# Pool's partial-context sums half a step later, and the FFN weights' split on seven other half steps

## Chip, core and metric

One core of a Trainium2 chip runs the whole program. The metric is device time in microseconds (us); the kernel before has a median of 628.89 us in three runs.

## What is computed

A pre-norm attention layer on 2048 nodes with 256 features, eight heads of 32, an adjacency matrix as mask, and a feed-forward network (FFN) behind it. Cut to what matters:

```python
h  = maximum(layernorm(x), 0)
hs = layer_norm(h) * ln1_scale + ln1_bias          # sources
ht = layer_norm(h_target) * ln1_scale + ln1_bias   # targets
q, k, v = (ht @ Wq + bq) / sqrt(32), hs @ Wk + bk, hs @ Wv + bv
logits = where(adj != 0, q @ k.T, -1e30)           # per head, 2048 x 2048
ctx  = softmax(logits) @ v
ht = layer_norm(ht + ctx @ Wo + bo) * ln2_scale + ln2_bias
out = x + ht + gelu(ht @ W1) @ W2
```

## The kernel before

After a start of about 60 us (norms, projections, keys stacked in SBUF) comes the attention loop, up to about 508 us, and then the output projection, the second norm and the FFN in four groups of 512 rows.

**The loop.** It runs over eight pairs, a pair being 256 target rows, two in each of four trips. Within a pair it runs over eight heads, and for each head over two blocks of 128 rows: sixteen half steps, numbered 0 to 15 (`j` in Pool's body). In a half step TensorE (PE) makes two scores of 128 x 1024 (`scores`, L1456), VectorE (DVE) adds the mask to each and takes its minimum (`masked_min`, L1180), GpSimd (Pool) joins the two minima of a row (`minrow`, L813), and ScalarE (ACT) takes the exp of 128 x 2048 (`exps`, L929). PE then turns the exponentials (`turn_probs`, L1495), DVE and ACT copy them out of PSUM (L1160, L943), and PE multiplies them with the values (`context`, L1512) two heads later. A head's scores are negated, so that the minimum stands for the maximum.

**The context's way.** A head's product comes as four parts on four groups of partitions. DVE copies it to `cpart` (`copy_context`, L1190) in odd half steps, and SyncE (SP) stores it (`store_part`, L521). After four heads SP waits for the stores and gathers the parts side by side (`gather`, L536); Pool waits for the gather and adds them in three additions (`add_parts`, L788 and L791); SP stores the sum (`store_sum`, L546), in its queue two context stores behind. There are two sums for each pair: that of heads 4 to 7 in half step 4 of the next pair, that of heads 0 to 3 in half step 12 of its own. `GATHER_AT` says in which half step of eight, and `SUM_LAG` how many half steps a sum stands behind its first head.

**Pool's queue.** Pool works in the order in which its instructions stand. In each half step it does the `minrow` first; then the sum, where one is due; then, in the half steps of `CONVERT_AT`, two sixteenths of the next pair's mask from int32 to float (`convert`, L736). In the last pair there is no next mask. There Pool splits the FFN's two weights into a high and a low part, 32 pieces (`split_weights`, L763 high, L768 low), four in each of the half steps 4 to 11, and then multiplies the context of the first two groups of rows by the reciprocals of the softmax sums (`normalise`, L748, four pieces for each group) in the half steps 13 and 14.

**Behind the loop.** PE's `project_out(0)` (L1593) waits for `normalise(0)`, and `project_out(1)` for `normalise(1)`; DVE centres the targets' rows (`centre`, L1213), adds the bias (L1280), and goes through the second norm (L1288 to L1317) with two small steps on Pool (L840, L843).

Of the kernel before, what the change touches and what calls it, by code (L numbers as in the profile page):

```python
# [56 lines left out]
VECTOR_FULLS = (0, 3, 4)  # L57
SCALAR_FULLS = (1, 2, 5, 6, 7)
PV_LAG = 2
GATHER_AT = 4  # L60
SUM_LAG = 2 * HG + GATHER_AT
DEN_STEP = 3
TURN_STEP = 5
# [9 lines left out]
def program(nc, x, adj, nodemask, h_target, ln1_scale, ln1_bias, Wq, bq, Wk, bk, Wv, bv, Wo, bo,  # L73
            ln2_scale, ln2_bias, W1, W2, out):
    with ExitStack() as ctx:
# [271 lines left out]

        STEPS = [("t", 0)] + [("s", g) for g in range(NG)] + [("t", g) for g in range(1, NG)]
        SOURCES = [k for k, (kind, _) in enumerate(STEPS) if kind == "s"]
        TARGETS = [k for k, (kind, _) in enumerate(STEPS) if kind == "t"]  # L350
        LAST_SOURCE = SOURCES[-1]

# [335 lines left out]
        def _(pool):  # L688
# [10 lines left out]

            PIECES = 16  # L700

            CONVERT_AT = (6, 7, 8, 9, 10, 11, 13, 14)
            step = [0]

            def small(ins):
# [24 lines left out]
            def convert(b, k, s, count):  # L730

                w = 2 * N // PIECES
                a = mask[:, b, :, :].rearrange("p a n -> p (a n)")[:, k * w:(k + 1) * w]
                pool.wait_ge(s, count)
                pool.nop(nofuse=True)
                pool.tensor_scalar(a, a.bitcast(I32), 0.0, NEG, ALU.is_equal, ALU.mult).then_inc(s_m, 1)  # L736

            WPIECES, SPLITS, SPLIT_FROM = 8, 4, 4
            NORM_FROM = 13

            def normalise(g):

                w = DC * GT // NORM_PIECES
                pool.wait_ge(s_cin[g], 16)
                pool.wait_ge(s_rsp[g], 16 * H)
                for k in range(NORM_PIECES):
                    c, at = k * w // GT, slice(k * w % GT, k * w % GT + w)
                    pool.tensor_tensor(cins[g][:, c, at], cins[g][:, c, at], rsps[g][:, c, at],  # L748
                                       ALU.mult).then_inc(s_cn, 1)

            def split_weights(j, low, k):


                w = N // WPIECES
                at = slice(k * w, (k + 1) * w)
                hi, lo = ((w1h, w1l), (w2h, w2l))[j]
                s, loaded = ((s_w1s, s_w1l), (s_w2s, s_w2l))[j]
                done = (NPAIR - 1) * PCH
                if not low:
                    if k == 0:  # L760
                        pool.wait_ge(loaded, 16)
                        pool.wait_ge(s_qk, done + (j and UCH * (W2H_HEAD + 1)))
                    pool.tensor_copy(hi[:, at], w12[:, j, at]).then_inc(s, 1)  # L763
                else:
                    if k == 0:
                        pool.wait_ge(s_qk, done + UCH * ((W1L_HEAD, W2L_HEAD)[j] + 1))
                        pool.wait_ge(s, WPIECES)
                    pool.tensor_tensor(lo[:, at], w12[:, j, at], hi[:, at].bitcast(F32), ALU.subtract).then_inc(s, 1)  # L768
# [14 lines left out]
            def add_parts(v):  # L783


                pool.wait_ge(s_gat, 16 * HG * (v + 1))
                for r in range(0, HG, 2):
                    pool.tensor_tensor(gathered[:, r, :], gathered[:, r, :], gathered[:, r + 1, :],  # L788
                                       ALU.add).then_inc(s_half, 1)
                pool.wait_ge(s_half, HG // 2 * (v + 1))  # L790
                pool.tensor_tensor(gathered[:, 0, :], gathered[:, 0, :], gathered[:, 2, :], ALU.add).then_inc(s_sumc, 1)  # L791
# [11 lines left out]
            def body(i, last):  # L803
                for t in range(BCH // 2):
                    p, j = t // (PCH // 2), t % (PCH // 2)

                    pp = (p - 1) % 2
                    fresh = not (last and p == 1)
                    pool.wait_ge(s_mx, i * BCH + 2 * t + 2)
                    if t >= MR // 2 or not (isinstance(i, int) and i == 0):  # L810
                        pool.wait_ge(s_exp, i * (BCH // 2) + t - MR // 2 + 1)
                    pool.nop(nofuse=True)
                    pool.tensor_scalar(minrow[:, t % (MR // 2):t % (MR // 2) + 1],  # L813
                                       minhalf[:, 2 * t % MR:2 * t % MR + 1],
                                       minhalf[:, (2 * t + 1) % MR:(2 * t + 1) % MR + 1], None,
                                       ALU.min).then_inc(s_nm, 1)
                    if t % H == GATHER_AT and i * BCH // 2 + t >= SUM_LAG:
                        add_parts((i * BCH // 2 + t - SUM_LAG) // H)
                    if fresh and j in CONVERT_AT:

                        load = 16 * (i + 2) if p == 1 else 16 * (i + 1)
                        for k in (2 * CONVERT_AT.index(j), 2 * CONVERT_AT.index(j) + 1):
                            convert(pp, k, (s_adj0, s_adj1)[pp], load)
                    if last and p == 1 and j >= SPLIT_FROM:
                        for n in range(SPLITS * (j - SPLIT_FROM), SPLITS * (j - SPLIT_FROM + 1)):
                            if n < 4 * WPIECES:
                                split_weights(n // (2 * WPIECES), n // WPIECES % 2, n % WPIECES)
                    if last and p == 1 and NORM_FROM <= j < NORM_FROM + 2:
                        normalise(j - NORM_FROM)

            body(0, False)
            for i in range(1, TRIPS - 1):
                body(i, False)
            body(TRIPS - 1, True)


# [862 lines left out]
```

## Time and profile before

| | us |
|---|---|
| median of three runs | 628.89 (628.63 to 631.01) |
| the profiled execution's own time | 628.11 |
| its span | 626.0 |
| PE matmul busy | 600.6 (96%) |
| DVE busy | 560.5 (90%) |
| ACT busy | 504.7 (81%) |
| Pool busy | 265.1 (42%) |

Busy time is a sum over the span. An engine that is busy for 96% is not so evenly; what holds it in the rest of the time is told by the waits: who waited for whom, with the total in us, the number of times, and the longest. The timeline lists instructions with start, duration, engine, line, output and inputs, and in square brackets how long the engine sat idle before, and what ended that. The clock column is the share of full speed that TensorE was granted.

### The profile page before, as it was taken

The numbers are of one execution on the slowest core, as the hardware profiler recorded it, in microseconds if no ns is written. First come the engines' busy times: TensorE is split into PE (matmuls) and PEld (weight loads), VectorE is DVE, ScalarE is ACT, GpSimd is POOL, SyncE is SP. The second block draws the span as 40 slices with busy tenths as digits, with TensorE's granted clock in tenths as the row PEclk, the third lists the DMA queues.
The fourth block names the chain that finished last, engine by engine and source line by source line (L and its number), as shares of the span: only waits on it lengthen the run. The fifth ranks groups of instructions, "written<-read, shape, count | busy, mean of one in ns | idle before, by whom it ended". The sixth has DMA issues, their size and how long they took to land.

```text
span 626.0 us, 19336 instructions
## 1 busy us (share of the span) xinstructions
PE 600.6 (96%) x7593; PEld 412.5 (66%) x7593; DVE 560.5 (90%) x1110; ACT 504.7 (81%) x743; POOL 265.1 (42%) x412
## 2 busy tenths in 40 slices
PE   4999899999999999899999999999997999999998
PEld 3565466666666666566666666666664667988788
DVE  6997899999999999999999999999996997675833
ACT  3666699999999998999999999999987987252541
POOL 3487036527605642671565277056417731311100
PEclk9999999999999999999999999999998999999999
DMA  8988851540281154018215401821563133052021
GB/s 292 371 191 186 284 175 52 176 114 28 70 227 54 54 177 111 28 53 237 61 53 173 115 28 61 229 61 53 181 226 94 53 107 99 9 168 68 2 67 35
DMA packets 57795, 75.50 MB, mean 121 GB/s; under 512 B 5198, under 2 KB 49131, under 8 KB 55531
## 3 DMA queue, kind: packets, MB, share of 16 engines
q1 hardware_dynamic: 57706, 74.29, 39.5%
q8 instruction: 60, 0.98, 0.7%
q14 instruction: 29, 0.23, 0.1%
HBM read 51.13 MB, written 16.84 MB: 109 GB/s over the span
## 4 chain that ended last, share of the span: by engine, by line
PE 48%; DVE 25%; ACT 8%; DMA 6%; issue 6%; POOL 3%; SPq 2%; DVEq 0%; POOLq 0%; ACTq 0%
DVE prob L1180 14%; PE score L1456 10%; DVE probT L1160 6%; ACT prob L929 5%; PE pv L1495 5%; PE trA L1512 4%; PE trA L1495 4%; PE pv L1512 4%; DMA gathered<-cparts_scr 3%; ACT probT L943 3%; DMA cparts_scr<-cpart 3%; PE score L1593 2%; PE score L1407 1%; PE trA L1619 1%; PE trB L1619 1%
## 5 line engine op out<-in xcount | busy, mean ns | idle before, releaser
L1180 DVE CUSTOM_DVE_ANT_0 prob<-score,mask 128x1024 f32<-128x1024 f32 x256 | 311.0, 1215 | 6.1 <-issue 3.1
L929 ACT ACTIVATE prob<-prob,minrow 128x2048 f32<-128x2048 f32 x128 | 256.0, 2000 | 7.3 <-POOL minrow L813 7.3
L1456 PE MATMUL score<-kst,qst 128*128 128x512 f32 x512 | 173.3, 440 | 1.8 <-DVE minhalf L1180 1.0
L736 POOL TENSOR_SCALAR mask<-mask 128x256 f32<-128x256 int32 x112 | 121.1, 1082 | 9.0
L813 POOL TENSOR_SCALAR minrow<-minhalf 128x1 f32<-128x1 f32 x128 | 37.2, 291 | 187.7 <-DVE minhalf L1180 183.8
L1456 PEld LDWEIGHTS score<-kst,qst 128*128 128x128 f32 x512 | 79.8, 189 | 45.8 <-issue 27.6
L1495 PE MATMUL trA<-ident,prob 64*128 64x64 f32 x1024 | 89.0, 227 | 6.5 <-ACT probT L943 5.7
L1495 PEld LDWEIGHTS trA<-ident,prob 64*128 64x128 f32 x1024 | 73.3, 138 | 33.2 <-ACT probT L943 11.3
L1495 PEld LDWEIGHTS pv<-ident,prob 64*128 64x128 f32 x1024 | 73.2, 138 | 27.5 <-DVE probT L1160 11.3
L1495 PE MATMUL pv<-ident,prob 64*128 64x64 f32 x1024 | 88.8, 227 | 1.9 <-ACT probT L943 1.0
L1495 PE MATMUL trB<-ident,prob 64*128 64x64 f32 x1024 | 89.1, 227 | 0.3 <-issue 0.3
L1495 PE MATMUL trC<-ident,prob 64*128 64x64 f32 x1024 | 89.1, 227 | 0.0
L1495 PEld LDWEIGHTS trB<-ident,prob 64*128 64x128 f32 x1024 | 73.3, 138 | 0.0
L1495 PEld LDWEIGHTS trC<-ident,prob 64*128 64x128 f32 x1024 | 73.3, 138 | 0.0
L943 ACT ACTIVATE probT<-trC 128x512 f32<-128x512 f32 x96 | 57.5, 599 | 9.9 <-PE trC L1495 8.6
L943 ACT ACTIVATE probT<-trB 128x512 f32<-128x512 f32 x96 | 57.6, 600 | 8.5 <-PE trB L1495 8.3
L1512 PE MATMUL trA<-probT,vals 128*32 128x256 f32 x1024 | 61.9, 382 | 0.8 <-ACT probT L943 0.8
L1512 PE MATMUL pv<-probT,vals 128*32 128x256 f32 x1024 | 61.9, 382 | 0.0
L1512 PEld LDWEIGHTS trA<-probT,vals 128*32 128x32 f32 x1024 | 30.2, 109 | 28.5 <-DVE probT L1160 8.7
L1512 PEld LDWEIGHTS pv<-probT,vals 128*32 128x32 f32 x1024 | 30.0, 109 | 28.2 <-DVE probT L1160 10.2
L1160 DVE COPY probT<-trA 128x512 f32<-128x512 f32 x63 | 43.2, 685 | 4.7 <-PE trA L1495 4.6
L1160 DVE COPY probT<-pv 128x512 f32<-128x512 f32 x63 | 43.2, 686 | 0.0
(167 smaller groups left out, 959.7 us busy)
## 6 DMA issues: line engine op xcount, KB each, us to landing
mask<-in_adj SPq DMA_DIRECT2D x8, 2048.0 KB, 9.9
cparts_scr<-cpart SPq DMA_DIRECT2D x64, 128.0 KB, 1.9
gathered<-cparts_scr SPq DMA_DIRECT2D x64, 128.0 KB, 2.8
qst<-parts_scr SPq DMA_DIRECT2D x28, 256.0 KB, 10.3
kst<-qst SPq DMA_DIRECT2D x48, 128.0 KB, 2.4
parts_scr<-mask SPq DMA_DIRECT2D x6, 512.0 KB, 6.1
ctx_scr<-gathered SPq DMA_DIRECT2D x16, 128.0 KB, 2.0
mask<-in_L_gnn_W SPq DMA_DIRECT2D x2, 1024.0 KB, 6.6
```

What stands on the lines that cost most here:

```text
L736: pool.tensor_scalar(a, a.bitcast(I32), 0.0, NEG, ALU.is_equal, ALU.mult).then_inc(s_m, 1)
L813: pool.tensor_scalar(minrow[:, t % (MR // 2):t % (MR // 2) + 1], minhalf[:, 2 * t % MR:2 * t % MR + 1], minhalf[:, (2 * t + 1) % MR:(2 * t ...
L929: act.activation(a, a, ACT.Exp, bias=minrow[:, t % (MR // 2):t % (MR // 2) + 1], scale=-1.0, accum_out=denrow[:, p % 2, c, h:h + 1]).then_ ...
L943: act.activation(half_of_turned(u, j), turned_bank(u, j), ACT.Copy).then_inc(s_evA, 1)
L1160: dve.tensor_copy(half_of_turned(u, j), turned_bank(u, j)).then_inc(s_evD, 1)
L1180: dve.tensor_tensor_reduce(out=prob[:, PLACE[t % PR], half * CH:(half + 1) * CH], in0=score[n % 2][:], in1=mask[:, p % 2, c, half * CH:(ha ...
L1407: mm = pe.matmul(projection(k, m), w[:, c, m * P:(m + 1) * P], turned(k)[:, c, :], start=(c == 0), stop=(c == DC - 1))
L1456: mm = pe.matmul(score[n % 2][:, k * GT:(k + 1) * GT], qst[:, p % 2, h, c * P:(c + 1) * P], kst[:, h, at:at + GT], start=True, stop=True)
L1495: mm = pe.transpose(place[half][:, b * HALF:(b + 1) * HALF], prob[rows_of, PLACE[t % PR], col:col + P], ident[rows_of, rows_of])
L1512: mm = pe.matmul(dst[HD * j:HD * (j + 1), 0:PAIR], vals[:, sblk, h * HD:(h + 1) * HD], probT[:, u % 2, sblk, :], start=(k == 0), stop=(k = ...
L1593: mm = pe.matmul(bank[j // 2][:, D * (j % 2):D * (j % 2) + D], cins[g][:, c, j * P:(j + 1) * P], wo[:, c, :], start=(c == 0), stop=(c == D ...
L1619: pe.matmul(dst, wh, ah, start=first, stop=False)
```

## The change

The partial-context sums move by half a step, from the half steps 4 and 12 of a pair to 5 and 13; the pair of mask conversions that stood in half step 13 moves to 12. In the last pair the 32 pieces of the weights' split move from four in each of the half steps 4 to 11 to the half steps 6 to 12, in numbers that differ, and the two `normalise` from 13 and 14 to 14 and 15, now ahead of the split in the program's text, though no half step has both.

```diff
@@ -57,7 +57,7 @@
 VECTOR_FULLS = (0, 3, 4)
 SCALAR_FULLS = (1, 2, 5, 6, 7)
 PV_LAG = 2
-GATHER_AT = 4
+GATHER_AT = 5
 SUM_LAG = 2 * HG + GATHER_AT
 DEN_STEP = 3
 TURN_STEP = 5
@@ -699,7 +699,7 @@
 
             PIECES = 16
 
-            CONVERT_AT = (6, 7, 8, 9, 10, 11, 13, 14)
+            CONVERT_AT = (6, 7, 8, 9, 10, 11, 12, 14)
             step = [0]
 
             def small(ins):
@@ -735,8 +735,10 @@
                 pool.nop(nofuse=True)
                 pool.tensor_scalar(a, a.bitcast(I32), 0.0, NEG, ALU.is_equal, ALU.mult).then_inc(s_m, 1)
 
-            WPIECES, SPLITS, SPLIT_FROM = 8, 4, 4
-            NORM_FROM = 13
+            WPIECES = 8
+
+            SPLITS_AT = {6: 5, 7: 5, 8: 3, 9: 3, 10: 8, 11: 4, 12: 4}
+            NORM_AT = (14, 15)
 
             def normalise(g):
 
@@ -821,12 +823,12 @@
                         load = 16 * (i + 2) if p == 1 else 16 * (i + 1)
                         for k in (2 * CONVERT_AT.index(j), 2 * CONVERT_AT.index(j) + 1):
                             convert(pp, k, (s_adj0, s_adj1)[pp], load)
-                    if last and p == 1 and j >= SPLIT_FROM:
-                        for n in range(SPLITS * (j - SPLIT_FROM), SPLITS * (j - SPLIT_FROM + 1)):
-                            if n < 4 * WPIECES:
-                                split_weights(n // (2 * WPIECES), n // WPIECES % 2, n % WPIECES)
-                    if last and p == 1 and NORM_FROM <= j < NORM_FROM + 2:
-                        normalise(j - NORM_FROM)
+                    if last and p == 1 and j in NORM_AT:
+                        normalise(NORM_AT.index(j))
+                    if last and p == 1 and j in SPLITS_AT:
+                        from_n = sum(c for at, c in SPLITS_AT.items() if at < j)
+                        for n in range(from_n, from_n + SPLITS_AT[j]):
+                            split_weights(n // (2 * WPIECES), n // WPIECES % 2, n % WPIECES)
 
             body(0, False)
             for i in range(1, TRIPS - 1):
```

## Rows read from the trace of the kernel before

**Rows 1.** Waits of ACT (60 to 515 us) and Pool: total us, times, longest

```profile
ACT prob L929 <- POOL minrow L813: 7.3, 5, 4.4
POOL gathered L788 <- DMA gathered<-cparts_scr: 34.7, 15, 5.4
```

**Rows 2.** Pairs 1 to 7: stretch, length, busy PE/PEld/DVE/ACT/POOL (instructions), clock, DMA, GB/s

```profile
120.74:174.99 54.25, 54.17 (x844) 35.33 (x838) 54.23 (x99) 52.05 (x73) 26.26 (x38) 1.00 0.36 105
174.99:229.56 54.57, 54.16 (x842) 35.30 (x834) 54.30 (x99) 52.14 (x73) 26.28 (x39) 1.00 0.34 101
229.56:285.60 56.04, 54.24 (x842) 35.16 (x834) 54.60 (x99) 52.27 (x73) 26.26 (x38) 1.00 0.35 101
285.60:339.87 54.27, 54.19 (x842) 35.35 (x838) 54.25 (x99) 52.15 (x73) 26.27 (x38) 1.00 0.35 104
339.87:394.64 54.77, 54.24 (x842) 35.42 (x838) 54.40 (x99) 52.15 (x73) 26.28 (x38) 1.00 0.35 104
394.64:449.21 54.57, 54.17 (x842) 35.33 (x834) 54.28 (x99) 52.15 (x73) 26.26 (x38) 1.00 0.36 105
449.21:505.23 56.02, 52.02 (x786) 33.85 (x775) 51.10 (x93) 49.01 (x69) 30.69 (x62) 0.97 0.43 138
```

**Rows 3.** Timeline of Pool, last pair, from half step 3: start, duration, instruction

```profile
459.19 0.28 POOL L813 TENSOR_SCALAR minrow<-minhalf 128x1 f32<-128x1 f32 x1 [2.69 <-DVE minhalf L1180]
462.73 0.28 POOL L813 TENSOR_SCALAR minrow<-minhalf 128x1 f32<-128x1 f32 x1 [3.26 <-DVE minhalf L1180]
468.38 1.42 POOL L788 TENSOR_TENSOR gathered<-gathered 128x256 f32<-128x256 f32 x2 [5.36 <-DMA gathered<-cparts_scr]
...
470.56 1.45 POOL L763 CAST qst<-mask 128x256 fp32r<-128x256 f32 x4
471.98 0.30 POOL L813 TENSOR_SCALAR minrow<-minhalf 128x1 f32<-128x1 f32 x1
```

**Rows 4.** Timeline of ACT: the exps of half steps 3, 4 and 5

```profile
461.14 2.00 ACT L929 ACTIVATE prob<-prob,minrow 128x2048 f32<-128x2048 f32 x1
...
463.60 2.00 ACT L929 ACTIVATE prob<-prob,minrow 128x2048 f32<-128x2048 f32 x1
...
472.31 2.00 ACT L929 ACTIVATE prob<-prob,minrow 128x2048 f32<-128x2048 f32 x1 [4.40 <-POOL minrow L813]
```

**Rows 5.** Timeline of DVE: last minima of half steps 5 and 6, next stall

```profile
464.53 1.21 DVE L1180 CUSTOM_DVE_ANT_0 prob<-score,mask 128x1024 f32<-128x1024 f32 x1
...
468.01 1.21 DVE L1180 CUSTOM_DVE_ANT_0 prob<-score,mask 128x1024 f32<-128x1024 f32 x1
...
475.68 0.69 DVE L1160 COPY probT<-trA 128x512 f32<-128x512 f32 x1 [3.19 <-PE trA L1495]
```

**Rows 6.** Busy time of one stretch after the stall, columns as in rows 2

```profile
475.00:480.00 5.00, 5.00 (x69) 3.97 (x70) 2.63 (x5) 3.85 (x7) 4.70 (x8) 0.66 0.50 138
```

**Rows 7.** Timeline of Pool, half step 4 of pair 3

```profile
247.59 1.44 POOL L788 TENSOR_TENSOR gathered<-gathered 128x256 f32<-128x256 f32 x2 [4.24 <-DMA gathered<-cparts_scr]
```

**Rows 8.** Groups by line: count, busy us, mean ns, idle before

```profile
L736 POOL TENSOR_SCALAR mask<-mask 128x256 f32<-128x256 int32 x112 | 121.1, 1082 | 9.0
...
L768 POOL TENSOR_TENSOR kst<-mask,kst 128x256 fp32r<-128x256 f32 x8 | 5.6, 735 | 0.0
```

**Rows 9.** Timeline of Pool: the second group's normalise

```profile
502.20 2.83 POOL L748 TENSOR_TENSOR cin<-cin,kst 128x256 f32<-128x256 f32 x4
```

**Rows 10.** Timeline of PE: start of both output projections

```profile
504.71 3.72 PE L1593 MATMUL score<-wo,cin 128*128 128x256 f32 x16
...
513.40 1.78 PE L1593 MATMUL score<-wo,cin 128*128 128x256 f32 x7
```

**Rows 11.** Timeline of DVE and Pool behind the loop

```profile
505.55 1.67 DVE L1213 SCALAR_TENSOR_TENSOR htin<-htin,mv_t,s_row 128x256 f32<-128x256 f32 x4
...
512.54 1.67 DVE L1310 SCALAR_TENSOR_TENSOR mask<-mask,mv,rows 128x256 f32<-128x256 f32 x4
...
513.21 1.12 POOL L843 TENSOR_TENSOR rstd<-vareps,half_neg 128x4 f32<-128x4 f32 x1
```

## Prediction

> **What bounds the kernel now.** I read the waits first, then the loop cut at its pairs, then the timeline of the worst place on one engine after another. Words used below: a pair is 256 target rows; it has sixteen half steps (0 to 15), one for each row block that is exponentiated. In a half step DVE makes two masked minima, Pool joins them into `minrow` (L813), ACT starts the exp (L929). Pool's queue is in order, so whatever Pool does after one `minrow` stands ahead of the next.
>
> ACT waited five times for a `minrow`, 7.3 us in all and 4.4 at the longest; Pool waited fifteen times, 34.7 us in all, for gathered context parts [rows 1]. So a late gather holds Pool, and five times that reached ACT. What it cost is read from the length of the pairs, cut at the first `minrow` of each [rows 2]: pairs 1 and 4 take 54.25 and 54.27, and pairs 2, 3, 5 and 6 take 54.57, 56.04, 54.77 and 54.57. In the floor pairs PE is busy for 54.17 of 54.25 and DVE for 54.23: there the loop runs at the pace of these two, and nothing on Pool can shorten it. The last pair, read over fifteen of its half steps (0 to 15), takes 56.02, and its clock column is 0.97 where the others have 1.00.
>
> The last pair's excess is seen on Pool [rows 3]. The `minrow` of half step 4 starts at 462.73; then Pool idles 5.36 until the gather lands at 468.38; the sum ends with the start of the next work at 470.56; four pieces of the weights' split (L763) follow in the same half step; and the `minrow` of half step 5 starts at 471.98. Its minima were ready at 464.53 + 1.21 = 465.74 [rows 5]. ACT idles 4.40 before that exp [rows 4], DVE then 3.19 for PE's transposes [rows 5], and from 475 to 480 the granted clock is 0.66, so about two thirds of that stretch went by at the lower of the clock's two levels, 1.2 GHz [rows 6]. Pair 3 has the same picture without the split: the gather ends a wait of 4.24 at 247.59 [rows 7].
>
> **What could come back.** Loop: the six pairs sum to 328.47; six at 54.25 are 325.50; the difference is 2.97. ACT's waits other than the 4.40 make 2.9 [rows 1], which agrees; pair 5's 0.52 is more than a wait of a few tenths explains, so I take 2.7 as Pool's. Last pair: fifteen half steps at the floor are 54.26 less one half step from odd to even, which is 3.54 (459.19 to 462.73 [rows 3]), or 50.72; so 5.30 are lost, and I take 5.25. Together 7.95 is the most that the change can win.
>
> **The sum one half step on.** Seven sums move from half step 4 to 5, eight from 12 to 13 (one more, after the loop, stays). From even to odd, minima are 3.21 apart (462.53, the `minrow`'s start [rows 3] less the 0.20 by which it trails, to 465.74 [rows 5]); from odd to even 3.48 (465.74 to 469.22 [rows 5]). A sum takes 2.2 (468.38 to 470.56 [rows 3]), and a `minrow` with its start 0.5.
> - Where the exp can wait: the `minrow` of odd half step 3 ended at 459.47 and its exp began at 461.14, 1.67 later; that of even half step 4 ended at 463.01 and its exp began at 463.60, 0.59 later [rows 3, 4]. This speaks against the move: the sum now stands ahead of the even ones, with the smaller slack.
> - What Pool can wait for a gather, counted from the end of the even `minrow`: before, 3.21 - 0.5 - 2.2 + 1.67 = 2.2 us; after, 3.21 + 3.48 - 0.5 - 2.2 + 0.59 = 4.6. The landing itself should not move, since SP issues stores and gathers after DVE's copies, not after the sum.
> - Pair 3's 4.24 lies within 4.6, so its exp isn't late; the shorter waits neither. All 2.7 come back. The last pair's 5.36 lies 0.8 beyond.
>
> The queues it is moved past: on SP, `store_sum` of the odd sums stands behind the context store of half step 7, that of the even sums behind half step 15, each two half steps behind the sum's new place; so SP waits no longer than now, and no store or gather is late. The two converts of half step 13 go to 12, where the sum stood: 2 x 1.08 = 2.16 [rows 8] in 3.21 less 0.5 = 2.7, as in half steps 6, 8 and 10. Nothing for both; if the cover failed, each microsecond over would push an odd exp only after 1.67.
>
> **The last pair.** The gather lands at 468.38 as before. Half step 5's `minrow` now starts at 465.94 and its exp when ACT is free, at 467.8. The sum ends at 470.56; half step 6's `minrow`, ready at 469.22, starts then and ends at 470.85. ACT, having done the exp of half step 5 (2.2) and one copy (0.5), would want it at 470.5. So 0.4 of ACT's 4.40 are left. Bounds on the path: 0, because PE needs this exp only after another two scores, and 0.5 if all passes on; I take 0.2. PE then doesn't idle for long, and the stretch at 0.66 should be gone, with its share of the 5.25.
>
> The splits: 32 pieces as before, on half steps 6 to 12 as 5, 5, 3, 3, 8, 4, 4. A high piece costs 0.36 (1.45 for four [rows 3]), a low one 0.735 [rows 8]. Half step by half step: 1.8; 2.6 (three high, two low); 2.2; 2.2; 2.9; 2.9; 2.9. The room is 2.7 after even and 3.0 after odd half steps: 10 and 12 run 0.2 over, ahead of odd exps, which have 1.67. Cost nothing, between 0 and 0.2. Their users are PE's FFN matmuls, after 520; the splits end near 493 in the old trace's time.
>
> **The end.** `normalise` of groups 0 and 1 moves from half steps 13 and 14 to 14 and 15. The second one now ends at 502.20 + 2.83 = 505.03 [rows 9]; that becomes the end of the first. PE starts `project_out(0)`, which waits for it, at 504.71 [rows 10]: 0.3 late, and 0.35 with the release. PE is what the chain of waits follows here, so I let all of it through: +0.35 (from 0 to 0.5). Group 1's would end near 508.5; PE wants it at 513.40 [rows 10]. It covers itself by 4.9 us.
>
> It now runs beside DVE's centring (L1213, four instructions, 1.67 from 505.55 [rows 11]), where Pool was idle. The nearest rows are L1310 of the same form, which took 1.67 for four too, beside Pool's L843 [rows 11]; so I charge nothing. The Trainium skill, page "SBUF — State Buffer", section "SBUF: two separate sides", says that a DVE instruction with two SBUF inputs and a GpSimd one that reads SBUF take an exclusive lock on a shared port pair, and the other waits; L1310's unchanged 1.67 does not show a price on DVE's side, though Pool's work there is tiny. By that rule the end would cost what the second rival has.
>
> **Sum.** The profiled execution took 628.11, of which 626.0 is span. 626.0 - 2.7 - 5.25 + 0.2 + 0.35 = 618.6, so 620.7 for such an execution. The median of the runs stands 0.78 above it, at 628.89; the same 7.4 off gives **621.5**.
>
> **Rivals.**
> 1. Forecast, 621.5: chance 0.74.
> 2. DVE and Pool take turns at the end. Four Pool pieces (2.83 [rows 9]) between DVE's four: centring ends at 510.0 instead of 507.2; about 0.6 is DVE's own wait on PE and 0.6 is room before PE's next transposes, so 1.6 to 2.2 reach PE: 623.5. For: both read two SBUF tensors, and Pool's pieces are large. Against: L1310. Chance 0.10.
> 3. The stall only moves. Half step 6's exp is the tight one; if the 0.4 grows to 1.5 there (a gather landing a microsecond later) and PE's idling again brings the lower clock, half of the last pair's loss stays: 2.6 more, 624.1. For: the landing depends on a full DMA queue. Against: 4.6 of room everywhere else. Chance 0.08.
> 4. Slower: the sum stands ahead of even exps, with 0.59 of slack. From a landing 4.6 us after the even `minrow` each microsecond counts, and a PE left idle loses clock. If all seven gathers at the pairs' start landed as late as the last pair's (5.36), each would lose 0.8 and perhaps as much again at the low clock, 1.5 x 7 = 10.5 against the 7.95 lost now, plus 0.35: 631.8. It would need the change to delay the gathers, by SP standing at `store_sum`; it has two half steps of room. Chance 0.03.
> 5. It does not do what it says: the waits end on Pool in the profile, but PE and DVE find the same time lost elsewhere; 628.9, chance 0.05.
>
> **Range and chances.** 0.5% is 3.1 us, about what a measurement of this kernel can tell from no change. Low end: all 7.95 won and nothing paid is 620.9, and the runs of before lie from 628.63 to 631.01, so 619.5. High end takes in rivals 2 and 3: 625.0. Faster by over 0.5% are cases 1 to 3, less a little for a mix of them: 0.89. Within: 0.07. Slower: 0.04.
>
> **What would show it.** The pairs 1 to 6 all at 54.2 to 54.4; ACT's waits on `minrow` down from 7.3 to under 1; the last pair's fifteen half steps near 51, its clock 1.00; `project_out(0)` starting on the end of `normalise` (a wait of PE on Pool of 0.3); the centring at 1.67 beside Pool. Wrong if a `minrow` of half step 6 or 14 holds ACT in several pairs, or if gathers land later than before.

## The result

The changed kernel takes 621.38 us (median of four runs, 620.91 to 621.68), the kernel before 629.15 us with one more run on the same chip; the ratio is 0.9856, with a 95% interval from 0.9834 to 0.9879. The profiled execution took 621.68 us, its span is 619.6 us, 6.4 less than the 626.0 of before. Line numbers from L740 on are two higher than before.

The waits of ACT in the loop and of Pool, as in rows 1; the columns are total us, times, longest:

```profile
ACT prob L931 <- POOL minrow L815: 1.5, 1, 1.5
...
POOL gathered L790 <- DMA gathered<-cparts_scr: 3.1, 1, 3.1
```

Five waits of ACT for a `minrow` became one, fifteen waits of Pool for a gather became one. Busy time of the pairs 1 to 7, cut as in rows 2, and from the last `minrow` to the end:

```profile
120.96:175.14 54.18, 54.12 (x842) 35.37 (x838) 54.18 (x99) 52.04 (x73) 26.13 (x38) 1.00 0.36 105
175.14:229.30 54.16, 54.08 (x842) 35.18 (x834) 54.16 (x99) 52.09 (x73) 26.13 (x38) 1.00 0.34 102
229.30:283.42 54.12, 54.10 (x842) 35.25 (x834) 54.12 (x99) 52.05 (x73) 26.18 (x38) 1.00 0.37 104
283.42:337.60 54.18, 54.14 (x842) 35.21 (x835) 54.18 (x99) 52.09 (x73) 26.16 (x38) 1.00 0.35 105
337.60:392.05 54.45, 54.26 (x842) 35.35 (x838) 54.31 (x99) 52.04 (x73) 26.16 (x39) 1.00 0.35 103
392.05:446.18 54.13, 54.10 (x842) 35.22 (x834) 54.13 (x99) 52.07 (x73) 26.21 (x38) 1.00 0.37 106
446.18:498.25 52.07, 50.22 (x785) 32.60 (x773) 50.81 (x93) 48.89 (x69) 27.90 (x57) 1.00 0.45 149
498.25:619.58 121.33, 115.95 (x834) 99.22 (x834) 78.06 (x187) 55.25 (x104) 18.01 (x24) 1.00 0.23 70
```

The pairs 1 to 6 sum to 325.22 instead of 328.47 [rows 2], the last pair's fifteen half steps take 52.07 instead of 56.02, and the end 121.33 instead of 626.0 - 505.23 = 120.8; the rest, 0.2, stands ahead of pair 1. So -3.25, -3.95, +0.55 and +0.2 make the 6.4.

What is left in the last pair is seen on Pool's timeline, where rows 3 stood before, and on ACT's, where rows 4 stood:

```profile
459.68 0.28 POOL L815 TENSOR_SCALAR minrow<-minhalf 128x1 f32<-128x1 f32 x1 [3.26 <-DVE minhalf L1182]
462.90 0.28 POOL L815 TENSOR_SCALAR minrow<-minhalf 128x1 f32<-128x1 f32 x1 [2.93 <-DVE minhalf L1182]
466.27 1.43 POOL L790 TENSOR_TENSOR gathered<-gathered 128x256 f32<-128x256 f32 x2 [3.10 <-DMA gathered<-cparts_scr]
467.78 0.73 POOL L793 TENSOR_TENSOR gathered<-gathered 128x256 f32<-128x256 f32 x1
468.49 0.28 POOL L815 TENSOR_SCALAR minrow<-minhalf 128x1 f32<-128x1 f32 x1
468.71 1.79 POOL L765 CAST qst<-mask 128x256 fp32r<-128x256 f32 x5
```

```profile
468.80 2.01 ACT L931 ACTIVATE prob<-prob,minrow 128x2048 f32<-128x2048 f32 x1 [1.47 <-POOL minrow L815]
```

The `minrow` of half step 5 goes out at once; the sum behind it waits 3.10 for the gather, and half step 6's exp is 1.47 late. The gather landed 6.59 us after the start of half step 4's `minrow` (459.68 to 466.27), where it was 5.65 before [rows 3].

The end, on PE, Pool and DVE, where rows 9 to 11 stood:

```profile
498.23 1.97 PE L1595 MATMUL score<-wo,cin 128*128 128x256 f32 x8 [0.42 <-POOL cin L750]
```

```profile
498.49 3.34 POOL L750 TENSOR_TENSOR cin<-cin,kst 128x256 f32<-128x256 f32 x4
```

```profile
498.57 3.54 DVE L1215 SCALAR_TENSOR_TENSOR htin<-htin,mv_t,s_row 128x256 f32<-128x256 f32 x4
```

`project_out(0)` waits 0.42 for `normalise(0)`, as worked out. But the centring takes 3.54 instead of 1.67 [rows 11], beside Pool's four multiplications, which take 3.34 instead of 2.83 [rows 9].

### The profile page after: what moved, and what is told of

Its sections match the earlier page's. It is cut to its first block, busy times and chain, and to the rows that moved or that the text cites. A ratio compares the mean times of both kernels' runs of the same rounds, so it can differ in the third digit from the quotient of the medians.

```text
span 619.6 us, 19336 instructions
## 1 busy us (share of the span) xinstructions
PE 599.1 (97%) x7593; PEld 411.6 (66%) x7593; DVE 561.0 (91%) x1110; ACT 504.0 (81%) x743; POOL 264.7 (43%) x412
## 4 chain that ended last, share of the span: by engine, by line
PE 80%; DVE 8%; ACT 4%; DMA 3%; issue 2%; POOL 2%; SPq 1%; DVEq 0%; POOLq 0%; ACTq 0%
PE score L1458 21%; PE trA L1497 10%; PE pv L1497 9%; PE trA L1514 8%; PE pv L1514 8%; DVE prob L1182 3%; PE score L1595 2%; ACT prob L931 2%; PE score L1409 1%; PE trA L1621 1%; DVE probT L1162 1%; PE trB L1623 1%; PE trA L1623 1%; PE trB L1621 1%; PE trA L1622 1%
```

## The experiments

Theory: ACT is late where the `minrow` stands in Pool's queue behind a sum whose gather is late; the two parts of the change and the gather's landing each have their own share. Rivals: the gain is the split's alone; the last pair's gather is late for another reason than the loads ahead of it; the slow centring comes from the order behind the loop and not from Pool.

**The two parts, each alone.** First the sums without the split:

```diff
-GATHER_AT = 4
+GATHER_AT = 5
-CONVERT_AT = (6, 7, 8, 9, 10, 11, 13, 14)
+CONVERT_AT = (6, 7, 8, 9, 10, 11, 12, 14)
```

> Only the sums and the one convert move (half steps 5 and 13); the split stays at four pieces in each of the half steps 4 to 11 and the two normalise stay in 13 and 14. Theory (the loop's loss was the sum's wait ahead of the next minrow): pairs 1 to 6 take 54.1 to 54.5 each, as with the whole change, 3.2 us less than before in all. In the last pair half step 5 has the late sum and then four pieces (1.45), so half step 6's exp is late by 2.5 to 3.5 us, with a low clock behind it, and half step 13 has sum and normalise (5.0), which makes an exp about 1.5 late; the last pair's fifteen half steps take 55 to 57. No price at the end: project_out(0) does not wait for Pool and the centring takes 1.67. Time: 3 us under the kernel before, so 625 to 627. Rival (the gain is the last pair's alone): 628 to 629.5 with pairs as before.

Measured: 624.5 us, ratio 0.9911 (0.9885 to 0.9938), the runs spread from 622.62 to 626.93. That is a little less time than expected. Then, on the changed kernel, the second part without the first:

```diff
-GATHER_AT = 5
+GATHER_AT = 4
-CONVERT_AT = (6, 7, 8, 9, 10, 11, 12, 14)
+CONVERT_AT = (6, 7, 8, 9, 10, 11, 13, 14)
-SPLITS_AT = {6: 5, 7: 5, 8: 3, 9: 3, 10: 8, 11: 4, 12: 4}
+SPLITS_AT = {6: 5, 7: 5, 8: 3, 9: 3, 10: 8, 11: 4, 13: 4}
```

> Only the last pair's split and normalise move; sums stay in half steps 4 and 12, the convert in 13. The split's last four pieces stand in 13 instead of 12, since 12 keeps its sum. Theory: pairs 1 to 6 lose 2.5 to 3.5 us over six times 54.2, as before. In the last pair the sum in half step 4 still waits for the gather (5.4), but half step 5's minrow no longer stands behind the four pieces (1.45): ACT's 4.4 falls to about 3, the fifteen half steps take 53.5 to 55. At the end project_out(0) waits 0.3 to 0.5 for normalise and the centring takes 3.5. Time 1 to 2 us under before: 627 to 628. Rival (the split was the last pair's whole loss): the fifteen half steps take 51 to 52, 624 to 625.

Measured: 628.97 us, ratio 1.0003 (0.9985 to 1.0021), where 1 to 2 us less were expected: no gain that can be told. Pairs 1 to 6 in one stretch, and the last pair's fifteen half steps, of the sums alone:

```profile
120.86:445.85 324.99, 324.66 (x5012) 211.48 (x5008) 324.99 (x589) 312.36 (x433) 156.97 (x228) 1.00 0.36 104
445.85:503.69 57.84, 53.62 (x794) 35.42 (x783) 52.68 (x95) 49.75 (x70) 30.71 (x62) 0.97 0.42 137
```

and of the split alone:

```profile
120.86:449.42 328.56, 325.16 (x5012) 211.81 (x5008) 326.41 (x589) 312.80 (x433) 157.25 (x228) 1.00 0.35 103
449.42:507.04 57.62, 51.84 (x785) 33.66 (x773) 51.12 (x93) 48.98 (x69) 27.86 (x57) 0.94 0.41 134
```

The loop's share, 3.5 us, is the sums' alone. In the last pair neither part helps by itself. With the sums alone the last `minrow` itself waits in Pool's queue, behind the second `normalise`, so the two lines are better compared from the pair's start to the end of the span: 177.4 with the sums alone, 178.9 with the split alone, 176.8 before, 173.4 with both. So both executions are slower there than before. The reason stands on Pool's timeline of the split alone:

```profile
462.92 0.28 POOL L815 TENSOR_SCALAR minrow<-minhalf 128x1 f32<-128x1 f32 x1 [3.25 <-DVE minhalf L1182]
471.41 1.40 POOL L790 TENSOR_TENSOR gathered<-gathered 128x256 f32<-128x256 f32 x2 [8.21 <-DMA gathered<-cparts_scr]
```

The gather landed 8.49 after half step 4's `minrow`, where the expectation had 5.4. So in this execution the miss is that of the landing: the split's worth of 1.45 was eaten by a gather almost 3 us later. Its nine other runs have no profile, so whether that holds for the median is not shown.

With the sums alone the gather was as late, 8.36 after the same `minrow`; four pieces of the split stand behind its sum, and half step 6's exp waits 3.88. Half step 13 has a sum and a `normalise`, and half step 14's exp waits 1.11. Its centring took longer too, though only the second half of Pool's second `normalise` (500.72 to 503.70) runs beside it:

```profile
502.32 2.46 DVE L1213 SCALAR_TENSOR_TENSOR htin<-htin,mv_t,s_row 128x256 f32<-128x256 f32 x4
```

By the medians the sums alone win 4.2 us (from 628.66), the second part alone nothing, and both together 7.8 and 7.3 in their two measurements: beside the moved sums the second part is worth about 3 us. How these divide among the split's place, the `normalise`'s and the landing was not separated.

**The late gather.** In the last pair SP's queue has eleven loads of weights, contexts, targets and rows ahead of the two context stores and the gather. On the changed kernel the stores and the gather were put behind the first two loads, ahead of the other nine (eight, the expectations say):

```diff
-            def load_ahead():
+            def load_ahead(first_gather):
...
+                first_gather()
                 for g in range(NG - 1):
                     load_context(g)
...
-            load_ahead()
-            first_stores(i, 1, False)
+            def first_gather():
+                store_part(i, H - 2)
+                store_part(i, H - 1)
+                gather(i, DC - 1)
+            load_ahead(first_gather)
+            first_stores(i, 1, False, True)   # without these three
```

> The changed kernel; in the last pair SP issues the two context stores and the gather of the pair before right behind the loads of W1 and W2, ahead of the other eight loads (three contexts, norm rows, targets, Wo), instead of behind all of them. Theory (the last pair's gather is late because these loads fill the DMA engines): the gather lands by half step 4's minrow or within 3 us of it, Pool's sum in half step 5 does not wait, ACT's wait of 1.5 in half step 6 is gone, the fifteen half steps take 50.6 to 51 instead of 52.1: 1 to 1.4 us less, 620.0 to 620.7. Rival (the lateness is that of the store itself at a pair's start, where queries and adjacency also load): the gather still lands after half step 5's minrow and the pair stays at 52. A price could come if the eight loads, issued later, land after normalise or the centring wants them.

Measured: 620.05 us, ratio 0.9857 (0.9825 to 0.9889). Pool and the fifteen half steps:

```profile
459.66 0.28 POOL L822 TENSOR_SCALAR minrow<-minhalf 128x1 f32<-128x1 f32 x1 [3.25 <-DVE minhalf L1189]
462.88 0.28 POOL L822 TENSOR_SCALAR minrow<-minhalf 128x1 f32<-128x1 f32 x1 [2.93 <-DVE minhalf L1189]
463.12 1.43 POOL L797 TENSOR_TENSOR gathered<-gathered 128x256 f32<-128x256 f32 x2
```

```profile
446.16:496.80 50.64, 50.19 (x785) 32.56 (x773) 50.64 (x93) 48.91 (x69) 28.02 (x58) 1.00 0.49 153
```

The sum no longer waits, ACT waits for no `minrow` at all, and the fifteen half steps take 50.64. The same edit on the kernel before, and on the split alone:

> The kernel before, with only the last pair's stores and gather issued ahead of the eight loads. Theory (in the last pair a landing later than 2.6 us after the start of half step 4's minrow reaches ACT one to one, and the four pieces of the split add their 1.45): the gather lands 2 to 3 us after it, ACT waits 0.5 to 2.0 in half step 5 instead of 4.4, the fifteen half steps take 51.5 to 53, the pairs 1 to 6 stay at 327.5 to 329: 625 to 627. Rival (the split alone makes the last pair's loss): ACT's wait stays above 3.5 and the time near 628.5.

Measured: 623.33 us, ratio 0.9902 (0.987 to 0.9934), below what was expected. The order of SP's queue by itself is worth 5.2 us to the kernel before (628.56 beside it): ACT's 4.40 shrink to 0.64 with the split where it was.

> The split and normalise moved as in the run of that part alone (last four pieces in half step 13), and the gather ahead of the loads; sums in half steps 4 and 12. Theory: with the late gather gone the split's move shows its own worth: ACT waits 0 to 0.6 in half step 5, the fifteen half steps take 50.7 to 51.5, 1 to 1.5 us less than the kernel before with the same order of loads, given back by 0.5 at the end; pairs 1 to 6 at 327.5 to 329. Time 624.5 to 626. Rival (the split's place is worth nothing): the same fifteen half steps as the kernel before with that order.

Measured: 623.92 us, ratio 0.9915 (0.9888 to 0.9943): less than expected, and no better than without the split's move. ACT waits 0.51 in half step 5 and the fifteen half steps take 51.35, against 0.64 and 51.26. Here the rival held for the time: the 1.45 is worth something only as far as the gather is late; in this profile the gather was 1.3 later than in the other one (sum's start at 465.93 against 464.74, both from a `minrow` at 462.8 or 462.9), and the end costs its 0.5.

Put together, the lateness of the sum (its start less the start of half step 4's `minrow`, on Pool's timeline) gives ACT's wait:

| kernel | sum's start | pieces between | ACT's wait | what was free |
|---|---|---|---|---|
| before | 5.65 | 1.45 | 4.40 | 2.70 |
| before, gather first | 1.88 | 1.45 | 0.64 | 2.69 |
| split alone, gather first | 3.17 | 0 | 0.51 | 2.66 |
| changed | 6.59 | 0 | 1.47 | 5.12 |
| changed, once more | 5.48 | 0 | 0.37 | 5.11 |
| normalise early | 5.86 | 0 | 0.76 | 5.10 |

The last column is start plus pieces less wait. With the sum in half step 4 it is 2.7, in 5 it is 5.1, in these six executions within 0.05; the three further ones below, with early `normalise`, give 5.15, 5.23 and 5.13. The two executions with a landing past 8, the sums alone and the split alone, don't fit: 5.9 and 3.2. There DVE's minima of half step 5 were 0.75 and 0.54 late too, and DVE's timeline shows why. The copy to `cpart` ahead of them waited for the context store that frees its buffer, one of the stores that stand behind the loads with the gather:

```profile
461.55 0.42 DVE L1190 COPY cpart<-trA 128x256 f32<-128x256 f32 x1 [0.66 <-DMA cparts_scr<-cpart]
```

```profile
464.92 0.42 DVE L1192 COPY cpart<-trA 128x256 f32<-128x256 f32 x1 [0.45 <-DMA cparts_scr<-cpart]
```

So a store that is late enough holds DVE as well as Pool. Of the other profiles only the split alone, gather first, has such a wait in the last pair, 0.54 ahead of half step 9: the nine loads now stand ahead of the next two stores, so the order of the queue moves the risk along.

**The end.** `normalise` in half steps 12 and 14, with the split from half step 3 on:

```diff
-SPLITS_AT = {6: 5, 7: 5, 8: 3, 9: 3, 10: 8, 11: 4, 12: 4}
-NORM_AT = (14, 15)
+SPLITS_AT = {3: 4, 4: 4, 6: 3, 7: 4, 8: 5, 9: 5, 10: 3, 11: 4}
+NORM_AT = (12, 14)
```

> The changed kernel with the two normalise in half steps 12 and 14 instead of 14 and 15; the 32 pieces of the split go to half steps 3, 4 and 6 to 11 (4, 4, 3, 4, 5, 5, 3, 4). Theory (both prices at the end come from normalise's place): project_out(0) starts without a wait on Pool, 0.4 to 0.5 earlier against the last minrow; the centring takes 1.67 again instead of 3.54; from the last minrow to the end 120.8 instead of 121.3. The rest as with the change: 620.5 to 621.3. Rival (the centring is slow for its place behind the faster loop, or from loads): it stays at 3.5 with Pool idle beside it.

Measured: 621.1 us, ratio 0.9874 (0.984 to 0.9908). Centring and end:

```profile
498.44 1.66 DVE L1215 SCALAR_TENSOR_TENSOR htin<-htin,mv_t,s_row 128x256 f32<-128x256 f32 x4
```

```profile
498.12:618.87 120.75, 115.39 (x833) 98.79 (x831) 76.17 (x187) 55.12 (x104) 14.67 (x20) 1.00 0.23 71
```

Both prices are gone, 0.58 in all; the time, within its interval, doesn't show so little. Then `NORM_AT = (12, 15)`, so that only the second stands beside the centring:

> As the kernel with early normalise, but group 1's normalise back in half step 15, beside DVE's centring; group 0's stays in 12. So PE is not held, and only Pool's four multiplications stand beside the centring. If Pool's reads are what slows the centring: 3.3 to 3.6 for its four instructions, and the end 0.2 to 0.6 longer than with both early (no later PE hides it now). Rival (it was PE's delay or the order of the two): 1.67 and no price.

```profile
499.19 3.54 DVE L1215 SCALAR_TENSOR_TENSOR htin<-htin,mv_t,s_row 128x256 f32<-128x256 f32 x4
```

```profile
498.86:620.17 121.31, 115.81 (x833) 98.94 (x832) 78.05 (x187) 55.14 (x104) 18.00 (x24) 1.00 0.23 70
```

PE isn't held by `normalise(0)` here, and the end takes 121.31 all the same (one execution, 622.27 us). So the slow centring alone costs as much as both prices together in the changed kernel: there the one seems to have covered the other. PE's wait without the slow centring was not run. What on Pool does it was asked with work that nobody waits for, in half step 15 of the kernel with early `normalise`, four multiplications that read two SBUF tensors, or eight memsets:

```diff
+if last and p == 1 and j == 15:
+    ...
+    for k in range(4):
+        pool.tensor_tensor(w12[:, 0, k * D:(k + 1) * D], vals[:, 0, :], vals[:, 1, :], ALU.mult)
```

> Both normalise early, and in half step 15 four extra multiplications of 128x256 on Pool that read two tensors of SBUF (the values) and write to a place that is no longer used; nobody waits for them. If reading SBUF on Pool beside a DVE instruction with two SBUF inputs is the cause: the centring takes 3.3 to 3.6, as in the changed kernel, though no data are shared. Rival (a matter of normalise's own buffers or its semaphores): 1.67.

```profile
499.15 3.34 POOL L833 TENSOR_TENSOR mask<-vals 128x256 f32<-128x256 f32 x4
```

```profile
499.23 3.54 DVE L1221 SCALAR_TENSOR_TENSOR htin<-htin,mv_t,s_row 128x256 f32<-128x256 f32 x4
```

```diff
+    for k in range(8):
+        pool.memset(w12[:, 0, k * D:(k + 1) * D], 0.0)
```

> As the one with the extra multiplications, but with eight memsets of 128x256 in their place, which read nothing and write about as long. If it is Pool's reads that hold DVE: the centring takes 1.67 to 1.8. If any work of Pool on SBUF does it: 3 or more.

```profile
497.75 2.08 POOL L832 MEMSET mask<- 128x256 f32 x8
```

```profile
497.85 1.66 DVE L1220 SCALAR_TENSOR_TENSOR htin<-htin,mv_t,s_row 128x256 f32<-128x256 f32 x4
```

Instructions on Pool that read two tensors slow DVE here, and those that only write don't. Nothing of `normalise` itself is needed for it. The ends agree: 121.19 with the reads, which nobody waits for, and 120.87 with the memsets (one execution each, 622.18 and 620.47 us).

**Both mends.** Gather first and `normalise` early, on the changed kernel:

> The changed kernel with the early normalise (half steps 12 and 14, the split from half step 3 on) and with the last pair's gather issued ahead of the eight other loads. If both prices are separate: 1.2 and 0.5 us less than the changed kernel, 619.3 to 620.2; the fifteen half steps 50.6 to 51, from the last minrow to the end 120.8. Rival (they cover each other, or W1 is not there in half step 3): one of the two stays, 620.2 to 621.

Measured: 620.17 us, ratio 0.985 (0.9814 to 0.9887). Once more beside the changed kernel, on one chip:

> The changed kernel once more, beside the version with the gather ahead of the loads and the early normalise, on one chip. ACT waits for one minrow, in half step 6 of the last pair, by the gather's landing (from the start of half step 4's minrow) less 5.0 us; the end takes 121.2 to 121.4. Time 621 to 622.5.

> The changed kernel with the gather ahead of the eight loads in the last pair and normalise in half steps 12 and 14, on the same chip as the changed kernel. Theory: 1.0 to 2.5 us less than it (the later the gather lands on this chip, the more), 619.5 to 620.7. Rival: within the spread of the runs, no difference.

Measured: 621.25 us (620.06 to 624.48) for the change, ratio 0.988 (0.9851 to 0.991), and 619.73 us (619.42 to 620.92) for both mends, ratio 0.9854 (0.9826 to 0.9882). The last pair and the end of the latter:

```profile
446.17:496.82 50.65, 50.61 (x786) 32.98 (x775) 50.65 (x93) 48.86 (x69) 30.71 (x61) 1.00 0.50 152
```

```profile
496.82:617.62 120.80, 115.44 (x833) 98.90 (x832) 76.22 (x187) 55.11 (x104) 14.66 (x20) 1.00 0.22 71
```

The two intervals overlap, so the 1.5 us between the medians is not shown by the times. The profiles show gains in the two places where they were expected: ACT's 0.37 in half step 6 is gone, with the fifteen half steps at 50.65 instead of 51.02, and the end takes 120.80 instead of 121.26. But the spans, 617.6 and 618.0, differ by half of that, since pair 5 took 54.70 in one and 54.17 in the other. The runs of the mended kernel also lie closer together, 1.5 us from lowest to highest against 4.4.

## Why the prediction came out as it did

The forecast was 621.5, and 621.38 was measured. The total was right, several of its terms were not, and that it came so close is luck: the misses cancelled.

**The loop: right in kind, too small.** 2.7 were forecast, 3.25 came, since the floor was set too high: 54.25 was the best pair of one execution, and the changed pairs take 54.12 to 54.18. A pair below 54.25 doesn't need the move: the split alone, with its sums in the old place, has one of 54.16 too (pair 1). The caution on pair 5 was right: it keeps 54.45 though ACT waits for no `minrow` in it; in other executions it took 54.2 or 54.7. In the last kernel shown above, where it took 54.70, the loss stands in half step 3: ACT waits 0.75 and DVE 0.37 for PE's transposes; what makes PE late there is open.

**Where the exp can wait: shown.** The prediction gave 2.2 us before and 4.6 after, from the end of the even `minrow`; with its 0.28 that is 2.5 and 4.9 from its start, and the table shows 2.7 and 5.1. A sum ahead of an exp with the smaller slack was no harm, since it has 3.48 instead of 3.21 to run in, and the gather one half step more to land.

**The last pair: the step that failed is "the gather lands at 468.38 as before".** It landed 0.9 later relative to half step 4's `minrow`, and in the nine profiles with all eleven loads ahead of it the sum started anywhere from 5.5 to 8.5 after that `minrow`. At the landing of before, the table's 5.1 would have left 5.65 - 5.12 = 0.5 of waiting; 0.4 was forecast (the 0.8 of the slack's own sum was too much). So the price per late microsecond was right, and one execution's landing was taken for the kernel's. The loss left is 52.07 - 50.64 = 1.4 instead of 0.2. That is the third rival, in its place and by its cause, and half its price (2.6 more); the low clock did not come with it: the clock column is 1.00, where it was 0.97. By the table the split's move is worth up to its 1.45, and only where the gather is late. That the second part as a whole was needed for the gain is shown by the times with the late gather in place (624.5 for the sums alone), not for a gather that is on time.

**The queues passed: right.** SP doesn't wait for a sum of the loop in the changed kernel's profile either; converts and split cost nothing that can be seen.

**The end: `normalise(0)` right, 0.42 of wait and 0.50 of shift against 0.35. The step that failed is "I charge nothing" for the centring.** The row that it was set against, L1310 beside L843, had the form on DVE's side but not on Pool's: L843 works on 128 x 4. With 128 x 256 on Pool's side the four centrings took 3.54, 1.87 more. This is the second rival's mechanism, with 3.54 where its taking of turns gave 4.5. Its price, 1.6 to 2.2 on PE, did not come: of the 1.87 only 0.44 to 0.56 reached the end where it stood alone (121.19 and 121.31 against 120.75), and next to nothing beside the 0.50 that PE lost anyway.

Loop and last pair miss by -0.55 and +1.1, the end by +0.2, and what stands ahead of pair 1 adds 0.2: the profiled span came out at 619.6 instead of 618.6. The median came closer than that, since the two profiled executions stood differently in their runs: 0.78 below the median that the forecast used, 0.3 above the one measured. That this 1.1 met the miss of 1.0 is chance.

## What to carry to other kernels

When an in-order queue holds both short work that others wait for and work that waits for a transfer, work out how late the transfer may land before the short work is late. Here the wait beyond that point grew one to one, and one execution's landing time is not a constant. Look first at what stands ahead of that transfer in its own queue: here nine of eleven loads could wait, and their place alone was worth 5.2 us to the kernel before. And when work is moved to an engine's idle stretch, ask what the neighbour reads there.

## What the runs showed of the hardware

Four DVE instructions with two SBUF tensors took 3.54 us instead of 1.66 beside Pool instructions that read two SBUF tensors of 128 x 256, whichever these were, and Pool's own four took 3.34 instead of 2.83; beside eight memsets DVE's took 1.66, and with Pool's multiplications beside only a part of them 2.46. DVE's minima, which have one input in PSUM and one in SBUF, took 1.16 to 1.23 in all 256 of the changed kernel, Pool at work beside them or not. The slow centring fits the exclusive lock of the Trainium skill, page "SBUF — State Buffer", section "SBUF: two separate sides", with a GpSimd instruction that reads SBUF against a DVE instruction with two SBUF inputs; the trace agrees that these two hold each other up, and that memsets don't. By that section the lock is held for the whole instruction; measured here it costs less than that: end to end the eight would make 1.67 + 2.83 = 4.5, and they were done within 3.6 (498.49 to 502.11).

Behind all eleven loads the gather landed 6.59 and 5.48 us after half step 4's `minrow` in two executions of the same program, and up to 8.49 in the variants of it; behind two loads the sums that waited for their gather started 1.9 and 3.2 us after it.
